# Cross-attention of a decoder layer: one more tile by the memory transpose, and copies placed ahead of exponentials

### What is the reference?

```python
q = _split_heads(einsum('bnd,df->bnf', layernorm(x), Wq)) * scale     # 16 heads of 64
sim = einsum('bhid,bhjd->bhij', q, k)                               # 155 keys
attn = softmax(sim, axis=-1)
out = einsum('bhij,bhjd->bhid', attn, v)
out = einsum('bnf,fd->bnd', out, Wout)
x = x + layernorm(out) * ln_scale + ln_bias
logits = layernorm(x) @ Wr + br                                     # router of the experts
```

### What was edited?

Tile 28 is also `crossing`, so its first 128 keys take the way through memory and VectorE's block transposes. In a turning step ScalarE copies parts 1 and 2 of the next rows around the exponentials of burst 0 (part 1 before, part 2 right after), and VectorE does parts 1 and 2 ahead of the scaling of burst 0, which moves behind part 3. In steps t = 1 to 3 (from tile 2) ScalarE copies both halves of the attention output before the exponentials of burst 2, and VectorE subtracts both halves before the scaling of burst 2. In steps t = 1 the transposes of the 27 last keys come after one more query product.

```diff
 def crossing(n):
-        return 0 < n < NT - G
+        return 0 < n <= NT - G
 def crossed(n):
-        return min(max(n - 1, 0), NT - G - 1)
+        return min(max(n - 1, 0), NT - G)
...
 # ScalarE, step
             if turning:
                 xt_copy(i + 1, 0)
+                xt_copy(i + 1, 1)
             if tiled(n + 1):
                 expo(n + 1, 0)
-            if crossing(n):
+            if turning:
+                xt_copy(i + 1, 2)
+            if crossing(n) and not (t == 1 and i):
                 pt_copy(n, 0)
-            if turning:
-                xt_copy(i + 1, 1)
             if tiled(n):
                 pt_copy(n, 2)
-            if turning:
-                xt_copy(i + 1, 2)
...
             if t == 1 and i and querying:
                 q_copy(i + 1, 1)
+                pt_copy(n, 0)
...
-            if tiled(n + 1):
+            early = t > 0 and n > 1
+            if tiled(n + 1) and not early:
                 expo(n + 1, 2)
             if tiled(n):
                 ot_copy(n, 0)
+                if early:
+                    ot_copy(n, 1)
+            if tiled(n + 1) and early:
+                expo(n + 1, 2)
             if deferred(i, t) and tiled(n - 1):
                 w_copy(n - 1)
-            if tiled(n):
+            if tiled(n) and not early:
                 ot_copy(n, 1)
...
 # VectorE, closing (tiles 28 to 30)
-            pt_copy(n, 1)
+            if crossing(n):
+                cross(n, 0)
+            else:
+                pt_copy(n, 1)
...
-            pt_copy(n, 4)
+            if crossing(n):
+                cross(n, 1)
+            else:
+                pt_copy(n, 4)
...
 # VectorE, step
             if tiled(n + 1):
                 top(n + 1, 1)
+            if turning:
+                xt_copy(i + 1, 1)
             if crossing(n):
                 cross(n, 0)
...
-            if tiled(n + 1):
+            if turning:
+                add_residual(n - 2)
+                xt_copy(i + 1, 2)
+            if tiled(n + 1) and not turning:
                 scale(n + 1, 0)
-            if turning:
-                xt_copy(i + 1, 1)
-                xt_copy(i + 1, 2)
-            if (t == 0 or t == 1 and i or n in (2, NT - 1)) and tiled(n - 2):
+            if (t == 1 and i or n in (2, NT - 1)) and tiled(n - 2):
                 add_residual(n - 2)
...
             if turning:
                 xt_copy(i + 1, 3)
+                scale(n + 1, 0)
                 cross(n, 1)
...
+            if crossing(n) and t > 0:
+                ot_copy(n, 0)
+                ot_copy(n, 1)
             if tiled(n + 1):
                 scale(n + 1, 2)
...
-            if tiled(n):
+            if t == 0:
                 ot_copy(n, 0)
-            if not deferred(i, t) and tiled(n):
                 ot_copy(n, 1)
...
-            if deferred(i, t) and tiled(n):
-                ot_copy(n, 1)
...
 # TensorE, step
-            if crossing(n):
+            if crossing(n) and not (t == 1 and i):
                 turn_p(n, 0)
...
             if asked and t == 1 and i:
                 queries(i + 1, 1)
+                turn_p(n, 0)
```

### What did one profiled run look like?

How to read it: one execution, slowest core, us unless ns; L and a number is a source line. 1 busy time by engine, 2 the same in 40 slices (tenths; PEclk the granted TensorE clock), 3 DMA queues, 4 the chain that set the end, 5 groups by cost and what they waited for, 6 DMA issues and landing times.

```text
span 1271.8 us, 31121 instructions
## 1 busy us (share of the span) xinstructions
PE 1227.1 (96%) x11916; PEld 981.7 (77%) x11916; DVE 973.5 (77%) x1957; ACT 633.6 (50%) x1814; POOL 401.7 (32%) x477
## 2 busy tenths in 40 slices
PE   9999999999999999999999999999999999999998
PEld 8988677777777777777877778777788876778886
DVE  6649778888786777988888888888887885755563
ACT  4446433443333654546545465455555644555552
POOL 3213444454532111212132121321212231555353
PEclk9999999999999999999999999999999999999999
DMA  8542144444323354747547475575656015554620
GB/s 266 173 140 67 61 159 144 160 157 138 113 88 116 125 118 104 211 111 209 142 138 198 119 206 141 144 189 126 171 144 196 18 60 183 200 169 155 205 84 23
DMA packets 213681, 180.37 MB, mean 142 GB/s; under 512 B 128089, under 2 KB 164977, under 8 KB 213538
## 3 DMA queue, kind: packets, MB, share of 16 engines
q1 hardware_dynamic: 205218, 154.81, 42.4%
q0 software_dynamic: 8320, 23.62, 5.3%
HBM read 111.50 MB, written 70.39 MB: 143 GB/s over the span
## 4 chain that ended last, share of the span: by engine, by line
PE 67%; DVE 18%; DMA 6%; ACT 5%; issue 3%; SPq 1%; POOL 0%; DVEq 0%; POOLq 0%; ACTq 0%
PE bank L71 17%; PE bank L73 15%; PE bank L72 15%; PE bank L2446 4%; PE bank L2474 3%; DVE b_prob L1936 2%; DVE b_neg_top L1925 2%; PE bank L2430 2%; DMA main_probs<-b_prob 2%; PE bank L1306 2%; ACT b_prob L1704 2%; DVE b_pt L1945 2%; PE bank L1276 1%; PE bank L2461 1%; DMA raw<-in_L_xattn_Wkv_dram 1%
## 5 line engine op out<-in xcount | busy, mean ns | idle before, releaser
L1704 ACT ACTIVATE b_prob<-bank,b_neg_top 128x155 f32<-128x155 f32 x496 | 187.7, 414 | 160.3 <-DVE b_neg_top L1925 160.3
L71 PE MATMUL bank<-turned_h,big_h 128*128 128x512 f32 x320 | 130.0, 406 | 3.5 <-ACT wide L1711 2.0
L73 PE MATMUL bank<-turned_h,big_l 128*128 128x512 f32 x320 | 125.3, 392 | 0.0
L72 PE MATMUL bank<-turned_l,big_h 128*128 128x512 f32 x320 | 124.8, 390 | 0.0
L1925 DVE TENSOR_REDUCE b_neg_top<-bank 128x6 f32<-128x930 f32 (+1 forms) x93 | 91.9, 1012 | 33.1 <-PE bank L2446 33.0
L71 PE MATMUL bank<-b_wo_h,b_ot_h 128*128 128x512 f32 x256 | 109.0, 426 | 7.9 <-DVE b_ot_l L1963 5.7
L1704 ACT ACTIVATION_READ_ACCUMULATOR b_prob<-bank,b_neg_top 128x1 f32 x496 | 107.0, 216 | 0.0
L73 PE MATMUL bank<-b_wo_h,b_ot_l 128*128 128x512 f32 x256 | 101.3, 396 | 0.0
L1936 DVE TENSOR_TENSOR b_prob<-b_prob,b_recip 128x930 f32<-128x930 f32 (+1 forms) x93 | 98.1, 1055 | 3.2
L72 PE MATMUL bank<-b_wo_l,b_ot_h 128*128 128x512 f32 x256 | 100.5, 392 | 0.0
L1639 POOL TENSOR_TENSOR b_y_rstd<-b_var,minus_half 128x1 f32<-128x1 f32 x32 | 21.5, 670 | 209.2 <-DVE b_var L1915 209.1
(11 more groups left out here) (362 smaller groups left out, 3293.1 us busy)
## 6 DMA issues: line engine op xcount, KB each, us to landing
b_pt<-main_probs SPq DMA_DIRECT2D x108, 160.0 KB, 3.7
wide<-in_L_ffn_W_dram SPq DMA_DIRECT2D x16, 1024.0 KB, 5.6
main_probs<-b_prob SPq DMA_DIRECT2D x54, 256.0 KB, 2.5
b_pt<-main_probs SPq DMA_DIRECT2D x108, 96.0 KB, 2.4
main_probs<-b_prob SPq DMA_DIRECT2D x27, 384.0 KB, 3.1
slot_rows<-empty_row SPq DMA_DIRECT2D x8, 1032.0 KB, 5.6
a_xr<-in_x_dram SPq DMA_DIRECT2D x32, 256.0 KB, 2.9
x_scratch<-a_xr SPq DMA_DIRECT2D x32, 256.0 KB, 2.4
```

Of the source, the lines that this page charges most:

```text
L71: pe.matmul(out, lh, rh, start=first, stop=False)
L72: pe.matmul(out, lh, rl, start=False, stop=False)
L73: return pe.matmul(out, ll, rh, start=False, stop=last)
L1704: last = act.activation(prob[:, n % 2, j, h:h + 2 * L2 - 1:2], burst_banks(n, b)[:, h, o:o + L2], ACT.Exp, bias=neg_top[:, n % 2, h, j:j + 1],
```

### What were the times without the change?

| | |
|---|---|
| time, median of 3 runs | 1268.16 us (1268.15 to 1268.73) |
| the profiled execution | 1273.5 us, span 1271.8 us |
| TensorE (PE) busy | 1227.1 us, 96% of the span |
| VectorE (DVE) busy | 973.5 us, 77% |
| ScalarE (ACT) busy | 633.6 us, 50% |
| GpSimd (POOL) busy | 401.7 us, 32% |
| chain that ended last | PE 67%, DVE 18%, DMA 6%, ACT 5% |
| DMA from the probabilities in SBUF to memory | 2.5 to 3.1 us to landing |
| DMA of the blocks back | 2.4 to 3.7 us to landing |

### What happened to the run time?

Change in run time: +0.47%.

The changed kernel takes 1274.58 us (median of 4, 1273.72 to 1276.79) against 1268.16 us for the kernel before (1266.1 to 1268.73): ratio 1.0047, 95% interval 1.0026 to 1.0068. It is slower, outside the predicted range and on the other side.

What follows compares the result with a forecast made beforehand. TensorE was taken to bound the kernel from 448 to 966 us, with only its few waits to win. The terms -6 - 2.5 + 0 + 2 gave -6.5 us, 1261.7 us, range 1254.5 to 1269.

Steps and rivals of the forecast that it cites:

- the attention output's two copies ahead of burst 2's exponentials: TensorE's eight waits for the output's low half, 5.5 us: VectorE subtracts sooner where the scaling delayed it, -2.5 us.
- Rows' parts ahead of the scaling: Six turning steps: part 1 is ready in time, so TensorE's wait before part 3 goes; 1.0 us each, -6 us.
- a later scaling of burst 2 in turning steps: Turning steps: smaller losses because burst 2 is scaled later, +2 us in the sum.
- Tile 28: Tile 28's step: four dropped transposes win 1.5 us, about 1.8 us lost at tile 29's scores; counted as net zero.
- The wait of tile 29's scores: Start of tile 28's step: scores need tile 28's burst-2 exponentials, which end near 981.6 us; about 1.8 us lost.
- The strongest way to a slower time: Burst 2's exponentials, 3 us late in 20 steps, delay next maxima and scores: +10 against -6, 1272 us; slower overall 0.14.

### Why was the prediction wrong?

The prediction was 1261.7 us, a gain of 6.5 us; the kernel became 6.4 us slower, 1274.58 us.

**The main cause is the attention output's two copies ahead of burst 2's exponentials.** Put alone into the kernel before, they make it 11.8 us slower (1281.98 against 1270.23 us). Taken out of the changed kernel they leave it 2.6 us slower than before instead of 6.4 (ratios 1.0017, 1.0002 to 1.0033, and 1.0047, 1.0026 to 1.0068). The prediction counted them as 2.5 us won. The mechanism stands in ScalarE's timeline at the end of step 23. Before:

```profile
899.32 0.40 ACT L1704 ACTIVATE b_prob<-bank,b_neg_top 128x155 f32<-128x155 f32 x1 [2.06 <-DVE b_neg_top L1925]
901.37 0.60 ACT L1733 ACTIVATE b_ot_h<-bank 128x512 fp32r<-128x512 f32 x1 [0.45 <-PE bank L2474]
903.29 0.60 ACT L1725 ACTIVATE turned_h<-bank 128x512 fp32r<-128x512 f32 x1
```

Changed:

```profile
899.42 0.60 ACT L1733 ACTIVATE b_ot_h<-bank 128x512 fp32r<-128x512 f32 x1 [4.11 <-PE bank L2488]
900.93 0.39 ACT L1704 ACTIVATE b_prob<-bank,b_neg_top 128x155 f32<-128x155 f32 x1
902.39 0.62 ACT L1739 ACTIVATE b_ws<-bank 128x512 f32<-128x512 f32 x1
902.87 0.63 ACT L1725 ACTIVATE turned_h<-bank 128x512 fp32r<-128x512 f32 x1
```

Tile 23's value products start at 899.25 us before and at 897.31 us changed. Before, ScalarE idled 2.06 us until the maxima were there, did the exponentials while TensorE made these products, and waited only 0.45 us more for them. Now it idles 4.11 us in one piece, then does two copies, the exponentials and the projection's copy in a row: the rows' first copy starts 5.56 us after the values instead of 4.04, 1.5 us late, and TensorE waits 2.38 us for the projection's bank. What the copies win (a step t = 3 is 1.0 us shorter) is less than the next step loses: 20.77 us instead of 18.77 where the clock held. The prediction saw that the exponentials come 3 us later and followed them only to the scaling and the maxima, not to the work queued behind them on ScalarE. Moving the projection's copy ahead of the exponentials did not shorten the turning step (19.38 us with it, 19.39 without): the rows' first copy still starts 5.56 us after the values, and other waits came up in place of that for the projection. In the changed kernel the early rows pay for most of this. Up to tile 27 its trace is even 1.5 us shorter than that of the kernel before (527.5 against 529.0 us), and 2.1 us longer than with the copies taken out (525.4). The loss against before stands behind that: 3.9 us in the step to tile 28, of which the delayed exponentials make a wait of 2.23 us, and 3.1 us in the last projection, told next.

**The clock was not in the sum.** The waits of 2.2 to 2.4 us on TensorE are followed, in some executions, by a few microseconds at its lower level of 1.2 GHz instead of 2.4: products spaced 0.43 us instead of 0.23. With the copies alone, turning steps with such a stretch took 21.15 to 21.59 us, those without 20.76. The mean granted clock of the timed runs was 0.997 to 0.998 for the kernel before, 0.995 for the changed one and 0.990 with the copies alone. Part of the loss goes with it: among 30 executions of the kernel before, the five granted 0.995 took 1272.1 to 1273.6 us and the five granted 0.997 took 1269.3 to 1271.1, where the changed kernel took 1275.0 and 1273.72. So an estimate from these is 1.4 to 4.4 us at the same clock, out of 6.4; the two sets were not run side by side. In the trace of the changed kernel the waits of 2.4 us passed without a fall, and a fall came at the end of the stage:

```profile
1046.00:1048.00 2.00, 1.29 (x7) 1.00 (x8) 1.96 (x6) 0.60 (x1) 0.59 (x1) 1.00 0.70 267
1048.00:1050.00 2.00, 2.00 (x9) 1.67 (x7) 1.66 (x6) 0.00 (x0) 0.87 (x1) 0.54 0.00 0
1052.00:1054.00 2.00, 2.00 (x6) 1.60 (x5) 1.59 (x10) 0.22 (x1) 0.00 (x0) 0.50 0.00 0
```

The last projection, from tile 30's transposes to its own end, takes 10.9 us there (1046.52 to 1057.46) and 7.8 us in the kernel before (1043.58 to 1051.42). With the 2.0 us that tiles 0 to 31 lose (594.5 against 592.5 us from values to values) and 0.5 us from before tile 0, that makes 5.6 us, and the first product of the experts starts at 1074.41 instead of 1068.65 us, 5.8 us late, close to the 6.4 us measured. In the trace of the kernel before, an execution slower than its median, the clock fell just behind that point (0.83 from 1080 to 1090 us), so the two spans end alike. That the change causes the fall at the last projection is not shown: it is there too with the projection's copy moved (11.0 us), but with tile 28 by memory alone, and with the copies taken out, the same waits of 0.2 to 0.8 us stand ahead of it and inside it, and it takes 7.8 us at full clock. The Trainium skill, page "TensorE: Matmul & The Clock Gate", section "HAM oscillation — how this bites in real kernels", tells of waits between pieces of matmul work after which the next piece starts throttled. The traces here agree in part: with the copies alone a granted clock of 0.67 and then 0.50 stands right behind a wait of 2.37 us, and in the changed kernel 0.54 behind a stretch with 1.29 us of work in 2 us, but six waits of 2.4 us in the changed kernel passed at full clock.

**Rows' parts ahead of the scaling: right in mechanism, wrong in size.** Counted as 6 us won. Alone, the turning steps win 1.4 us each, 8.5 us in six, and the next steps give back 0.75 each, 4.6 us, in waits for the output's low half that grew from 5.5 to 10.3 us; the kernel gains 2.0 us (1268.26 against 1270.23). By the code the residual and the scaling still have to be done by VectorE, and what is put behind the rows is late for the next thing that TensorE asks for; which of the moved pieces makes the low half late was not tried. The +2 us that the sum held for a later scaling of burst 2 in turning steps had no row behind it; the diff moves burst 0's scaling there, and the 4.6 us given back are what the runs show in that place.

**Tile 28: counted as zero.** The wait of tile 29's scores was predicted at 1.8 us and measured at 2.23. Missed was the queue: in the changed kernel the first stores of tile 28 were issued at 969.60 and 970.00 us behind 2 MB of expert weights issued at 966.89, the second took 11.9 us to land, and its blocks were asked for at 981.94. The Trainium skill, page "DMA: Bandwidth & Descriptors", section "Queues, rings and completion order", states that each DMA engine takes a ring's descriptors in order. The 11.9 us agree, against a median of 3.4 for the 28 stores of this size, though no run separates the order in the queue from sharing the DMA engines with the weights. Alone on the kernel before, tile 28 by memory costs 4.6 us (1273.93 against 1269.34), of which the steps from tile 27 to 31 show 1.45 (64.9 against 63.45); at the same granted clock of 0.997 its four executions took 1272.0 to 1274.8 us, those of the kernel before 1269.3 to 1271.1. In the changed kernel taking it out wins nothing that could be measured (1274.22 us, at a mean clock of 0.994). The trace of that kernel has 19.08 us for step 28, with the same wait for the exponentials and a granted clock of 0.77 to 0.81 behind it, and the changed kernel has 19.12 us at full clock, so those two do not tell what tile 28 costs there.

**The sum.** Alone, the three parts give -2.0, +11.8 and +4.6 us, 14.4 together, where all at once cost 6.4: the rows' early parts take 1.4 us out of just the steps that the copies lengthen (20.77 to 19.39 us), and with all at once the granted clock is 0.995 where it is 0.990 with the copies alone. In step 28 nothing is saved: 1.8 us by memory alone and a wait of 2.2 us for the exponentials make 4.0, and the changed kernel loses 3.9. The rest of the gap was not located. The strongest way to a slower time was put at 1272 us through late maxima and scores in the next steps. The sign and nearly the time came true, but that is luck: with the copies alone the steps t = 1 and t = 2 are as before (20.03 and 18.03 us), and the loss came through ScalarE's queue and the clock. Not tried alone was the later place of the 27 last keys' transposes in steps t = 1. The kernel with the copies taken out has it and the one with nothing but the rows' early parts has not: their steps t = 1 take 20.42 and 20.80 us, their steps t = 2 18.43 and 18.08, so in sum it moves almost nothing there.

### What carries over to other kernels?

Before work is moved behind a wait on an in-order engine, ask what that engine did during the wait: the exponentials here filled a gap, and moving them left the gap empty and made everything queued behind them late. If the wait that shows up is taken away and the step keeps its length, look at the engine's whole queue and not at the semaphore. On a kernel bound by TensorE a single long wait can cost more than its length through the clock, so compare the longest waits as well as their sum, and check what large transfer stands in a queue before a small one on the path is added to it.

### What did the runs show of the hardware that was not expected?

TensorE kept or lost its clock behind waits of the same length: the traced execution of the changed kernel with tile 28 by TensorE again had half-clock stretches in three of six turning steps, that of the changed kernel in none, though both waited 2.4 us six times. The time of one program goes with it. The four executions of the changed kernel order by the clock they were granted: 1273.72 us at 0.997, 1274.15 at 0.996, 1275.0 at 0.995, 1276.79 at 0.991.
